# Narrow-head attention with transposed scores: maxima from row products in two 64-row tiles, folded into the products

## What was changed

In layers s, x and 2 the work goes in groups of four heads and all 256 queries of a batch. The scores are made twice. The row product (queries on the partitions) serves the maximum alone; the heads of a group lie in two tiles of 64 rows, and two such products are issued one after the other into the two row banks. The maxima of the group are split in a high and a low part, transposed by TensorE and written by ScalarE into two spare rows of the query tile, against ones in the key tile, so that the second product, with keys on the partitions, yields scores less their maximum. ScalarE takes the exponential of two banks at once, and the result is used by the value product as it stands. The sums come from columns of ones among the values. Layer 0 goes the same way without row tiles; its sums come from a product. Layer 3 still transposes its probabilities, a pair of units to an item, and makes one value product of 256 queries. Queries are put in their tiles by DMA instead of multiplications, keys of x and 2 by way of DRAM. A new list of ticks is made from the dependences of the steps.

The diff replaces nearly the whole program. Its core:

```diff
-TURN_LAG, PV_LAG, RECIP_LAG, NORM_LAG = 2, 4, 4, 5
+SG = 4
+RING = 5
+R_BANKS, T_SLOTS = 2, 2
+TURN_LAG, TURNED_RING, PROBS_RING = 2, 8, 3
...
+        _units = [(0, qt, 0) for qt in range(2)] if _s.layer == "0" else [
+            (hp, qt, j) for qt in range(2) for j in range(2) for hp in range(2)]
+        while _cur in ROW_AT:
+            _cur += 1
+        for _hp, _qt, _j in _units:
+            ROW_AT[_cur] = Row(_group, _hp, _qt, _j)
+            _cur += 1
...
-        ps_s = bank("ps_s", 2)
-        ps_t = bank("ps_t", 2)
-        ps_o = bank("ps_o")
-        ps_g = bank("ps_g", 2)
-        ps_p = bank("ps_p")
+        ps_r = bank("ps_r", R_BANKS)
+        ps_t = bank("ps_t", 2 * T_SLOTS)
+        ps_o = bank("ps_o")
+        ps_g = bank("ps_g")
...
+            def row(r):                                   # TensorE
...
+                if r.n >= R_BANKS:
+                    pe.wait_ge(row_free, r.n - R_BANKS + 1)
...
+                    rows = slice(r.hp * HW, (r.hp + 1) * HW)
+                    pe.matmul(to[:, 0:s.keys], q_tiles[rows, s.b, r.hp, g.g, r.j, q], k_tiles[rows, s.b, r.hp, g.g, 0:s.keys],
+                              start=True, stop=True, tile_position=(r.hp * HW, 0)).then_inc(row_full, 1)
+
+            def turned_maxima(item):
+                g = item.args[0]
+                pe.wait_ge(split_done, 2 * g.n + 2)
+                to = ps_t[:, 2 * (item.m % T_SLOTS), :]
+                heads = 1 if g.slot.layer == "0" else 2
+                for qt in range(2):
+                    for j in range(heads):
+                        mm = pe.transpose(to[:, j * SQ + qt * P:j * SQ + (qt + 1) * P], maxima[:, 2 * qt + j, :], w("ident"))
+                mm.then_inc(turn_full, 1)
+
+            def turned_scores(item):
+                g, hp, cc = item.args
+                s = g.slot
+                pe.wait_ge(turn_free, g.shift.m + 1)
+                banks = [ps_t[:, 2 * (item.m % T_SLOTS) + c, :] for c in range(2)]
+                if s.layer == "s":
+                    pe.wait_ge(constants, 3)
+                    for c in range(2):
+                        pe.matmul(banks[c], ident_b[:, :], dist_b[:, c, :].unsqueeze(1).to_broadcast([P, 2, SQ]),
+                                  start=True, stop=False)
...
+                        key = (2 * cc + c) * P
+                        mm = pe.matmul(banks[c], k_tiles[:, s.b, hp, g.g, key:key + P],
+                                       q_tiles[:, s.b, hp, g.g, :, :].rearrange("p j q -> p (j q)"),
+                                       start=s.layer != "s", stop=True)
...
+            def value_products(v):
...
+                    for c in range(2):
+                        for i in range(4):
+                            p = probs[:, v.items[i // 2].e % RING, :, :, :]
...
+                            mm = pe.matmul(o[32 * i:32 * (i + 1), high * SQ:(high + 1) * SQ],
+                                           v_head(s.layer, s.b * s.chunks + chunk, high * 4 + i, low),
+                                           p[:, c, i % 2, :], start=(g.g == 0 and chunk == 0), stop=final,
+                                           tile_position=(0, 32 * i))
...
+            for t in range(FIRST_TICK, LAST_TICK + 1):
+                if t in ROW_AT:
+                    r = ROW_AT[t]
+                    if r.group.slot.layer == "0":
+                        row(r)
+                    elif (r.j if r.group.slot.layer == "3" else r.hp) == 0:
+                        row(r)
+                        row(ROW_AT[t + 1])
...
+                if s.layer in "0x2":                      # VectorE, row(r)
+                    dve.tensor_reduce(to, src[:, 0:SK], AX.X, ALU.max, negate=True).then_inc(row_free, 1)
+                    return
...
+                if item.kind == "scores":                 # ScalarE, turned(item)
...
+                    if g.slot.layer == "s":
+                        for j in range(2):
+                            ins = act.activation(to[:, :, j, :], src[:, :, j * SQ:(j + 1) * SQ], ACT.Exp,
+                                                 scale=-slope(4 * g.g + 2 * hp + j))
+                    else:
+                        ins = act.activation(to.rearrange("p c j q -> p (c j q)"), flat, ACT.Exp)
```

The glue from layer x to layer 2, every step of which waits for the one before it, is placed as a chain in the new list:

```diff
+    elif layer == "x":
+        end = chain(b, tick, first, [Step("PE", "out_proj", "ox"), Step("DVE", "residual", "box")])
+        end = norm(b, tick, end, "g2", "e2", "x")
+        bias, sig = end, []
+        for r in range(2):
+            pe = at(Step("PE", "ffn_a", r, after=bias, b=b), tick)
+            bias = [at(Step("DVE", "ffn_bias", "b12", r, after=[pe], b=b), tick)]
+            sig.append(chain(b, tick, bias, [Step("ACT", "silu_exp", r), Step("ACT", "silu_log", r), Step("ACT", "silu_recip", r)]))
...
+        end = chain(b, tick, prods, [Step("PE", "ffn_down", "w3"), Step("DVE", "residual", "b3")])
+        end = norm(b, tick, end, "g3", "e3", "x")
+        end = norm(b, tick, end, "gq", "eq", "y")
+        end = q_stacks(b, tick, end, "q2", "y", None, "2")
```

More of the change, by code:

```diff
@@ L213 @@
[L213 to L242, removed]
@@ L245, in ctx_norm @@
[L245 to L259, removed]
@@ L313, with __init__ @@
-LAST_X = max(u.n for u in UNITS if u.slot.layer == "x")
-def program(nc, first_w, rest_w, early_w, cols, bv_rows, bv3_row, x_t, ctx_t, dist, mask, out):
+        self.groups = []
+class Group:
+    def __init__(self, slot, g, n):
+        self.slot, self.g, self.n = slot, g, n
+        self.t_items = []
+class Row:
+    def __init__(self, group, hp, qt, j):
+        self.group, self.hp, self.qt, self.j = group, hp, qt, j
+        self.head = 2 * hp + j
+class Turned:
+    def __init__(self, kind, *args):
+        self.kind, self.args = kind, args
@@ new lines, with __init__, at @@
+class Values:
+    def __init__(self, group, part, items):
+        self.group, self.part, self.items = group, part, items
+class Step:
+    def __init__(self, eng, name, *args, after=(), pv=None, turned=None, b=0):
+        self.keys_moved = False
+        self.eng, self.name, self.args, self.b = eng, name, args, b
+        self.after, self.pv, self.turned = list(after), pv, turned
+ROW_AT, TURN_AT, PV_AT, STEPS = {}, {}, {}, []
+MOVED = [0, 0]
+def at(step, tick):
+    step.tick = max([tick] + [s.tick + (0 if s.eng == step.eng == "PE" else 1) for s in step.after])
+    STEPS.append(step)
+    step.moved, step.keys_moved = list(MOVED), "k_move" in {s.name for s in STEPS}
+    return step
@@ new lines, with chain, norm @@
+SLOTS = [Slot(layer, b) for layer in "0sx23" for b in range(B)]
+SLOT = {(s.layer, s.b): s for s in SLOTS}
+GROUPS, ready = [], {("0", 0): 1, ("0", 1): 1}
+last_glue, last_o, last_pair = [], [], []
+QREADY, OFREE = {}, {}
+def chain(b, tick, first, steps):
+    out = list(first)
+    for s in steps:
+        s.b = b
+        s.after += out
+        out = [at(s, tick)]
+    return out
+def norm(b, tick, first, g, e, dst):
+    return chain(b, tick, first, [
+        Step("PE", "centre"), Step("ACT", "square"), Step("PE", "variance"), Step("ACT", "log"),
+        Step("ACT", "rstd"), Step("DVE", "scale", g, dst), Step("DVE", "shift", e, dst)])
@@ new lines, with __init__, last_layer @@
+VSREADY, KSREADY, FC0 = {}, {}, {}
+MOVE_TICKS, K_OUT_TICKS = 4, 2
+class Unit:
+    def __init__(self, n, row):
+        self.n, self.row, self.b, self.h, self.qt = n, row, row.group.slot.b, 4 * row.group.g + row.head, row.qt
+UNITS3, UNIT_AT, VALUES3, PROBS3 = [], {}, {}, []
+def last_layer(s, cur, last):
+    for p in range(PAIRS):
+        group = s.groups[p // 2]
+        ready_q = QREADY["3", s.b, p // 2]
+        i = s.b * PAIRS + p
+        cur = max(cur, ready_q.tick + 1)
+        if i >= 2:
+            cur = max(cur, VALUES3[i - 2][1].tick - TURN_LAG)
+        for qt in range(2):
+            for j in range(2):
+                row = Row(group, p % 2, qt, j)
+                ROW_AT[cur] = row
+                UNITS3.append(Unit(len(UNITS3), row))
+                row.unit = UNIT_AT[cur] = UNITS3[-1]
+                cur += 1
+            t = cur - 1 + TURN_LAG
+            while t in TURN_AT:
+                t += 1
+            item = TURN_AT[t] = Turned("probs3", UNITS3[-2])
+            item.tick, item.k = t, len(PROBS3)
+            PROBS3.append(item)
+        first_at = cur - 1
+        before = [VALUES3[i - 2][1]] if i >= 2 else []
+        rec = at(Step("DVE", "recips", i, after=before, b=s.b), max(first_at + 3, max(PV_AT) + 1))
+        val = at(Step("PE", "values3", i, after=[rec] + last, b=s.b), PROBS3[-1].tick + 2)
+        back = [VALUES3[i - 2][2]] if i >= 2 else []
+        turn = at(Step("ACT", "recip_turned", i, after=[val] + back, b=s.b), 0)
+        norm3 = at(Step("DVE", "normalise3", i, after=[turn], b=s.b), 0)
+        VALUES3[i] = (rec, val, norm3)
+        last = [norm3]
+        if p == PAIRS - 2:
+            FC0[s.b] = at(Step("PE", "fc", 0, after=[norm3] + last_glue, b=s.b), norm3.tick + 1)
+            last_glue[:] = [FC0[s.b]]
```

(52 more changed lines are left out.)

1403 lines of the change are left out of this document (761 added, 642 removed).

## What the kernel has to compute

```python
# 0: one head of 128, scores not scaled          x = softmax(q k^T) v + x
# s: 16 heads of 8, 256 keys, distance bias      x = norm(x + proj(softmax(q k^T/sqrt(8) - slope_h*|i-j|) v))
# x: 16 heads of 8, 512 context keys             x = norm(x + proj(softmax(q k^T/sqrt(8)) v)); x = norm(x + gated_silu_ffn(x))
# 2: 16 heads of 8, 512 keys of norm(context)    x = x + proj(softmax(norm(x)Wq k^T/sqrt(8)) v); x = x + silu_mlp(x)
# 3: 16 heads of 64, 512 context keys, a mask    x = norm(x + proj(softmax(mask(q k^T/sqrt(128))) v))
```

## The kernel as it stood

| What | Value |
|---|---|
| Timed, median of 3 runs | 490.06 us (489.01 to 1442.44) |
| Profiled execution, its own time | 489.04 us |
| Its span in the trace | 486.9 us, 10644 instructions |
| TensorE matmuls busy | 441.7 us (91%) |
| VectorE busy | 343.4 us (71%) |
| ScalarE busy | 308.9 us (63%) |
| GpSimd busy | 77.9 us (16%) |
| Chain that ended last, by engine | PE 68%, DVE 11%, issue 9%, ACT 8% |

### Profiler output for the unedited kernel

One profiled execution on the slowest core, in us unless ns is written; L12 is line 12 of the kernel. 1 busy time (PEld: TensorE's weight loads), 2 busy tenths in 40 slices (PEclk: granted clock), 3 DMA queues, 4 the chain that ended last, 5 costly groups with the idle time before them and its releaser, 6 DMA issues.

```text
span 486.9 us, 10644 instructions
## 1 busy us (share of the span) xinstructions
PE 441.7 (91%) x3650; PEld 302.1 (62%) x3650; DVE 343.4 (71%) x962; ACT 308.9 (63%) x839; POOL 77.9 (16%) x86
## 2 busy tenths in 40 slices
PE   1869899998999898998999989999899999999995
PEld 0446566764776576666766666676566666656663
DVE  0265877778988976579665898888766677567671
ACT  1223777758786868687777766775557645556651
POOL 0105500003700270101801009110001100000000
PEclk9997999999999999999999999999999999999999
DMA  8900000000000000000000000000000000000000
GB/s 280 380 1 2 1 2 2 1 2 1 1 2 1 3 2 1 1 1 2 1 2 1 1 1 2 1 2 2 1 1 1 2 2 0 1 1 3 1 12 11
DMA packets 2292, 8.97 MB, mean 18 GB/s; under 512 B 320, under 2 KB 1472, under 8 KB 1984
## 3 DMA queue, kind: packets, MB, share of 16 engines
q1 hardware_dynamic: 2240, 8.30, 4.6%
HBM read 8.04 MB, written 0.26 MB: 17 GB/s over the span
## 4 chain that ended last, share of the span: by engine, by line
PE 68%; DVE 11%; issue 9%; ACT 8%; DMA 1%; POOL 1%; SPq 0%; DVEq 0%; ACTq 0%
PE ps_t L507 16%; PE ps_o L527 13%; PE ps_s L499 9%; PE ps_s L488 7%; DVE neg_max L650 4%; PE ps_o L534 3%; ACT probs L815 3%; PE ps_g L560 2%; PE ps_p L603 2%; ACT probs_t L824 2%; PE ps_p L613 2%; PE ps_g L564 2%; PE ps_g L572 1%; PE ps_g L553 1%; PE ps_g L580 1%
## 5 line engine op out<-in xcount | busy, mean ns | idle before, releaser
L507 PEld LDWEIGHTS ps_t<-w_sb,probs 128*128 128x128 f32 x912 | 107.8, 141 | 62.2 <-ACT probs L815 28.5
L507 PE MATMUL ps_t<-w_sb,probs 128*128 128x128 f32 x912 | 140.6, 276 | 4.5 <-ACT probs_t L824 2.8
L815 ACT ACTIVATE probs<-biased,neg_max 128x256 f32<-128x256 f32 (+1 forms) x128 | 78.6, 614 | 79.6 <-DVE neg_max L662 79.2
L815 ACT ACTIVATE probs<-ps_s,neg_max 128x512 f32<-128x512 f32 x132 | 90.9, 689 | 59.6 <-DVE neg_max L650 58.2
L650 DVE TENSOR_REDUCE neg_max<-ps_s 128x1 f32<-128x512 f32 x132 | 89.1, 684 | 34.5 <-PE ps_s L499 34.3
L670 DVE COPY probs_t<-ps_t 128x512 f32<-128x512 f32 (+1 forms) x130 | 80.3, 618 | 0.6 <-issue 0.4
L917 POOL TENSOR_SCALAR q_split_heads<-q_all,col_sb 128x256 fp32r<-128x256 f32 x56 | 51.0, 932 | 148.1 <-DVE q_split_heads L741 148.1
L527 PE MATMUL ps_o<-probs_t,vals 128*8 128x128 f32 (+2 forms) x1312 | 67.2, 276 | 2.4 <-DVE attn_high L690 0.8
L824 ACT COPY probs_t<-ps_t 128x512 f32<-128x512 f32 (+1 forms) x130 | 67.3, 518 | 2.8 <-PE ps_t L507 2.8
L662 DVE CUSTOM_DVE_ANT_0 biased<-ps_s,neg_mask 128x512 f32<-128x512 f32 x64 | 43.8, 686 | 31.1 <-PE ps_s L488 31.1
L527 PEld LDWEIGHTS ps_o<-probs_t,vals 128*8 128x8 f32 (+2 forms) x1312 | 50.6, 111 | 15.8 <-issue 14.6
(11 more groups left out here) (118 smaller groups left out, 556.0 us busy)
## 6 DMA issues: line engine op xcount, KB each, us to landing
w_sb<-rest_w SPq DMA_DIRECT2D x1, 4096.0 KB, 18.0
vals<-early_w SPq DMA_DIRECT2D x1, 1344.0 KB, 8.8
ctx_sb<-ctx_t SPq DMA_DIRECT2D x1, 512.0 KB, 4.4
bv_sb<-bv_row SPq DMA_DIRECT2D x1, 512.0 KB, 18.5
w_sb<-first_w SPq DMA_DIRECT2D x1, 384.0 KB, 3.1
x<-x_t SPq DMA_DIRECT2D x1, 256.0 KB, 3.3
vals<-dist SPq DMA_DIRECT2D x1, 256.0 KB, 9.8
attn<-mask SPq DMA_DIRECT2D x1, 256.0 KB, 10.1
```

The costliest lines, as they stand in the source:

```text
L507: mm = pe.transpose(ps_t[:, u.n % 2, c * P:(c + 1) * P], probs[:, u.n % 3, c * P:(c + 1) * P], w("ident"))
L815: act.activation(probs[:, u.n % 3, 0:s.keys], src, ACT.Exp, bias=neg_max[:, u.n % 8:u.n % 8 + 1], scale=-1.0 if s.bias else 1.0, accum_out ...
```

## Timing with the edit

The edit cost 11.3% of the run time.

The changed kernel took 544.76 us in the median (543.93 to 701.45, four runs, the highest again a single outlier); the kernel before took 489.53 us beside it. The ratio of the two is 1.1133, with a 95% interval of 1.1087 to 1.1178: 11% slower, 55 us. I had forecast 386 us.

A forecast was written before the change was run, and what follows sets the result against it. TensorE was taken to bound the kernel from 36 to 475 us. Start 42, layers 46, 60, 60 and 123, tail 13 and waits 40 us gave 384 us of span, 386 us timed, range 350 to 430.

The forecast's parts named there:

- 640 of its 912 transposes: In the three narrow-head layers, 640 of 912 transposes on TensorE would be dropped, worth 99 us.
- The step that failed: Layers s, x and 2, at about 7.5 us a group: about 46 us for s, 60 us each for x and 2.
- The start: The stretch ahead of the self-attention layer was to take 42 us instead of 36.
- its four terms: TensorE per group: four row pairs 2.0 us, eight transposed products 3.5, value products 2.1, shifts 0.6; 8 us at most.
- Row tiles side by side: In the narrow-head layers, two 64-row tiles forming the scores for the maximum were expected to run side by side.
- The waits I allowed, 40 us: Waits where one batch's glue, some 45 dependent steps from cross-attention through the feed-forward, no longer hides behind the other batch.
- The last layer and the tail: The last layer keeps its transposes and stays near 123 us; the tail adds 13 us.
- The other side: Row tiles one after another, maxima waiting on two banks, glue chains of 20 us a boundary: about 500 us; slower 0.06.

## Looking back

### Why the prediction was wrong

The prediction said 386 us: TensorE bounds the kernel, the change drops 640 of its 912 transposes, the layers with narrow heads cost what their groups of four heads cost, and 40 us of waits come in where a batch no longer hides the other's glue. The kernel took 544.76 us, 55 us more than the one before.

**The main cause of the slower kernel.** The products that the change saves on TensorE are lost again in waits, and the start and the last layer are longer on top. From the first row product of s to the first of the last layer both kernels need about the same, 317.2 us after and 312.5 before: the products of the narrow heads fell by 24 us in it (from 213.8 to 189.5; 7 us more of them run behind that point), the time in which TensorE does nothing grew by 26 us (from 21.0 to 46.8). Layer s starts 34.2 us later than before, and the last layer with the tail takes 17.9 us more. One origin of these losses is that a batch of a layer no longer covers the chain of dependent steps to the next one. Two stretches show it best: before the first row product of layer s the changed kernel needs 70.3 us, the kernel before 36.1 us; and between the last row product of x and the first of layer 2 lie 39.0 us, where there were 2.

For the second stretch this is shown by experiment. With layer 2's norm and query projection put ahead of the feed-forward, so that its queries no longer wait for it, and the same number of products, the stretch fell to 15.3 us and the kernel by 20 us, to 524.34 us; with the feed-forward left out altogether it fell to 15.1 us and the kernel by 39 us, to 505.41 us. Not all of it is the chain: the last layer's key and value products stand between its steps in TensorE's queue, 11 us of the chain that ended last, and no run moved them alone.

For the first stretch it is read from the traces alone. The first batch leaves layer 0 at 38.4 us instead of 28.5, and from there to the first row product of s pass 32.0 us instead of 7.6. The steps at which the first batch has its output of layer 0, before and after:

```profile
28.08 0.43 DVE L700 TENSOR_TENSOR x<-attn,x 128x256 f32<-128x256 f32 x1
37.87 0.48 DVE L942 SCALAR_TENSOR_TENSOR x<-y,col_sb,x 128x256 f32<-128x256 f32 x1
```

Within these 32 us lie the second batch of layer 0, preparation of x and 2, and the writes of the keys, which held ScalarE's queue for 6.1 us; behind 45 us TensorE was busy for only 10.9 of 25.3 us. With layer 2's preparation moved out s began 4 us earlier, no more than it did in two runs that changed nothing ahead of it; moving the key writes to another queue won nothing there. No run brought the start back to 36 us, and what would is open.

**The step that failed: the layers were priced as their groups alone.** The prediction gave s, x and 2 their 24 groups, 46, 60 and 60 us, and nothing for the rest that TensorE does in them: projections, norms, the feed-forward of the other batch, and the keys and values of later layers. That rest took 80.9 us; the kernel before spends 77.7 us on it in the same layers. Each product charged up to the start of the next one:

| From the first row product of s to that of the last layer, us | Prediction | Measured |
|---|---|---|
| products of the narrow heads | 166 | 189.5 |
| TensorE's other work | 0 | 80.9 |
| TensorE waits | 40 | 46.8 |
| sum | 206 | 317.2 |

That is 111 us of the miss of 160. The start (42 us forecast, 70.3 measured) is 28 us of it, the last layer with the tail (136 and 156.2) 20 us. By layer, the narrow heads took 60.7 of the 80.1 us of x, where 60 were forecast, and 64.5 of the 104.9 us of layer 2; other work took 8.9 and 29.8 us, and TensorE idled for 10.5 and 10.6. In s they took 55.0 of 93.2 us against 46, with 20.0 us of other work and 18.2 us idle. A group was priced at about 7.5 us, though its four terms (2.0, 3.5, 2.1 and 0.6 us) add up to 8.2; counted wherever its products run, it took 8.1 us in x, 9.0 in layer 2 and 7.5 in s, where 5.75 had been taken.

**The transposes were worth less than 99 us.** I took 640 transposes at 0.154 us, a busy time that counts the tail of each. In a row they start 0.109 us apart, four of them 0.44 us, and the transposed product of 512 float32r columns that stands for them starts 0.34 us ahead of the next. One such product replaces four transposes: almost an exchange. Charged from start to start, the 640 transposes cost 77.4 us, and all products of the narrow heads of s, x and 2 cost 213.7 us of TensorE before and 196.7 us after. The saving was 17 us, or some 43 us at an equal clock, an estimate: the shift (17.0 us), the bias (5.7 us) and the value products (45.0 against 41.3 us) took back much of what transposes and row scores gave (164.0 to 129.0 us).

**Row tiles side by side was right in mechanism.** Where both banks are free, the two products of a pair start within 0.01 us of each other. But with only two banks the second often waits for VectorE to read the bank of the pair before, with the queue behind it: together started 21 of 32 pairs in s, 14 in x and 9 in 2. Issued one at a time, the kernel took 542.79 us, no difference that can be told. The Trainium skill, in TensorEngine Tiling (Array Packing), Gotcha 1: PSUM Pressure, has row tiles write to different banks and leaves their synchronization to the software; in this kernel that synchronization is the wait for VectorE, and with it only 44 of the 96 pairs started together.

**The clock was not in the sum.** TensorE ran at 1.2 instead of 2.4 GHz for 117 us of the changed kernel and for 8 us of the one before. In two runs that changed nothing ahead of s, the clock did not fall before 44 us, and s began at 66.2 us and not at 70.3. Falls came after stretches in which it waited, as after the 25.3 us of glue ahead of s, where it was busy for 10.9 us. In s the mean was 0.68. With the key writes on the sync engine's queue, a group of s took 11.1 us at half and 8.0 us at the full clock. With dummy products only in TensorE's waits, s fell from 93.2 to 83.2 us at a mean clock of 0.85, so half the clock cost at least 10 us there; but the kernel stayed at 543.86 us, with 26.8 us of dummies in it. Of TensorE's 460.2 busy us 97 were at half the clock; at the full clock they would be some 49 us fewer, an estimate from products that took twice as long. How much of that the kernel would give back is open, so the clock stands beside the waits as a part of the loss that no run has measured.

**The waits I allowed, 40 us, were right as a number by luck.** I meant the boundaries between layers. The 39.0 us behind x look like them, but TensorE was busy for 31.8 us of these; its 46.8 idle us between s and the last layer lie for the most part inside the layers, 18.2 of them in s.

**The last layer and the tail** were put at 136 us and took 156.2 us, 138.3 before. Here pairs existed before too, but 60 of 64 started together then and 36 of 64 now; the row products cost 46.0 us from start to start instead of 34.0, and half of that layer's values, now made inside it, cost 7.5 us. The two come to 19.5 us; the transposes gave back 4.4 us (31.4 instead of 35.8). That is near the 17.9 us by which the stretch grew. This is read from the two traces and no run isolated it.

**The other side was named with 500 us**: row tiles that run one after the other, waits on the two banks, and exposed chains of 20 us a boundary. I gave it 6 in 100. The waits on the banks came, though issuing the rows one at a time gained nothing; the chains came at nearly double, 39.0 us behind x and a start 34 us later.

### What to carry to other kernels

Price a layer with all that its engine does in it: in the trace of the kernel before, 77.7 us of the narrow layers were projections, norms and preparation, and they stay. When one formulation takes away small instructions and adds large ones, price both from start to start at the same clock, not by the busy time of a group. When a change makes the batches shorter, or cuts them in fewer and larger pieces, count the dependent steps between two layers against the other batch's length: the list of ticks of the changed kernel has layer x end at tick 156 and layer 2 begin at tick 184, and layer 0 end at tick 4 and layer s begin at tick 29. Both holes could be seen without a run. Look first for a step in that chain that can be taken earlier; taking one projection ahead of the feed-forward gave 20 us here with no work removed, more than any change to how the products were issued. It was a probe and not a usable edit, since layer 2's queries then lack the feed-forward; moving the last layer's preparation out of the hole is the edit left to try.

### What the runs showed of the hardware

Two row tiles of 64 rows on float32r products of 512 columns run fully side by side if their banks are free: 491 to 502 ns each at the full clock, started 0.01 us apart. Such a pair held TensorE for 0.42 to 0.44 us before the next product started, as long as one of them alone.

From start to start, a float32r product of 512 columns on all 128 rows took 0.34 us at the full clock and 0.79 us at half; a float32 transpose of 128 x 128 0.109 us at the full clock and 0.214 us at half.

Issuing a write of 512 KB from SBUF to DRAM held the issuing queue for 0.5 to 3.9 us, on ScalarE and on the sync engine alike. The Trainium skill, in DMA: Bandwidth & Descriptors, Issuing engines are not separate DMA queues, calls the time on the sequencer to initiate a DMA usually small beside the DMA itself. Here it was not small for the engine: the fourth of four writes in a row held ScalarE's queue for 3.83 us, and the first batch of layer s took 39.6 instead of 48.2 us with the writes on the other queue.

Dummy products raised the granted clock of layer s from 0.68 to 0.85 and shortened the layer. The Trainium skill, in TensorE: Matmul & The Clock Gate, Terms, puts the penalty of a throttled time at about that time multiplied by 1 - K/N; by that, 117 us at half would be an estimate of 58 us. No run here shows as much: 117 us at half fell to 77 us with the dummies in the waits, and the kernel's time did not move, though the dummies themselves took 26.8 us of TensorE. The only gain measured is the 10 us of layer s.
